# Decoder layer on one core: the front computed in halves of 512 columns, ranks from sign sums, and moves at the ends of batches

**Profiler page.** The page is one execution under the profiler, slowest core; times in us unless marked ns, Lnnn a source line. Parts: engine busy times, 40 slices in busy tenths (PEclk is TensorE's granted clock), DMA queues, the critical chain, the costliest instruction groups (busy, mean ns, idle before and its releaser), DMA issues.

```text
span 274.0 us, 3457 instructions
## 1 busy us (share of the span) xinstructions
PE 232.2 (85%) x1064; PEld 174.1 (64%) x1064; DVE 220.2 (80%) x404; ACT 157.6 (58%) x291; POOL 163.6 (60%) x152
## 2 busy tenths in 40 slices
PE   0896969997968999995998499989797999978973
PEld 0341449564647687674967397867585988867851
DVE  0499999899879889999499867699987599934852
ACT  2555794777565577466535615777467586523530
POOL 3435027689878797869926956476979177412002
PEclk9999875998997977979597799999799999999995
DMA  7990794285436425254212403204050400000001
GB/s 259 380 369 8 131 166 103 67 126 154 126 81 101 118 42 151 51 102 114 43 68 86 120 33 98 57 0 131 24 153 2 117 20 19 0 22 0 20 0 38
DMA packets 21244, 25.37 MB, mean 93 GB/s; under 512 B 1677, under 2 KB 19478, under 8 KB 20968
## 3 DMA queue, kind: packets, MB, share of 16 engines
q1 hardware_dynamic: 20328, 23.98, 34.5%
q10 hardware_dynamic: 898, 1.18, 1.3%
HBM read 23.96 MB, written 1.20 MB: 92 GB/s over the span
## 4 chain that ended last, share of the span: by engine, by line
PE 34%; DVE 14%; issue 5%; ACT 4%; POOL 0%; DVEq 0%; POOLq 0%; ACTq 0%
PE psA L550 4%; PE psA L551 4%; PE psA L555 4%; DVE psS L1018 4%; PE psS L382 4%; DVE prods L1027 3%; PE psS L594 3%; PE psA L548 3%; PE psS L528 2%; PE psS L568 2%; PE psA L419 1%; PE psS L374 1%; ACT L839 1%; PE psS L512 1%; ACT psS L701 1%
## 5 line engine op out<-in xcount | busy, mean ns | idle before, releaser
L1018 DVE TENSOR_TENSOR_SCAN psS<-psS,dBu 128x512 f32<-128x512 f32 x64 | 78.0, 1220 | 7.5 <-ACT psS L701 7.2
L1294 POOL TENSOR_TENSOR dBu<-Bb,du 128x1024 f32<-128x1024 f32 x32 | 75.5, 2361 | 1.4 <-DVE du L998 1.2
L701 ACT ACTIVATE psS<-delta,aneg 128x256 f32<-128x256 f32 x128 | 55.1, 470 | 21.1 <-DVE prods L1027 20.2
L1304 POOL TENSOR_TENSOR psm<-prods 128x512 f32<-128x512 f32 x30 | 38.3, 1275 | 37.0 <-DVE psS L1018 35.8
L1027 DVE TENSOR_TENSOR prods<-psS,Cb 128x512 f32<-128x512 f32 x64 | 43.0, 673 | 0.0
L382 PE MATMUL psS<-psm,s_pkC 128*128 128x256 f32 x120 | 36.5, 435 | 0.0
L382 PEld LDWEIGHTS psS<-psm,s_pkC 128*128 128x128 f32 x120 | 25.3, 223 | 5.1 <-issue 1.6
L1271 POOL TENSOR_SCALAR ve<-mv 128x1 f32<-128x1 f32 (+1 forms) x20 | 4.3, 216 | 35.3 <-DVE mv L1049 24.0
L550 PE MATMUL psA<-ew_hi,x2h 128*128 128x512 f32 x60 | 24.4, 407 | 0.0
L551 PE MATMUL psA<-ew_lo,x2h 128*128 128x512 f32 x60 | 24.1, 402 | 0.0
L555 PE MATMUL psA<-ew_hi,x2l 128*128 128x512 f32 x60 | 19.2, 401 | 0.0
(11 more groups left out here) (197 smaller groups left out, 482.6 us busy)
## 6 DMA issues: line engine op xcount, KB each, us to landing
Bb<-bc_rows SPq DMA_DIRECT2D x16, 512.0 KB, 6.6
Cb<-bc_rows SPq DMA_DIRECT2D x16, 512.0 KB, 5.5
prods<-in_ew SPq DMA_DIRECT2D x2, 512.0 KB, 8.0
s_xT<-in_xT SPq DMA_DIRECT2D x1, 1024.0 KB, 10.3
dBu<-in_ew SPq DMA_DIRECT2D x2, 512.0 KB, 11.1
s_x<-in_x SPq DMA_DIRECT2D x1, 1024.0 KB, 13.1
out<-th SPq DMA_DIRECT2D x8, 128.0 KB, 1.7
s_pkC<-in_pkC ACTq DMA_DIRECT2D x1, 577.5 KB, 4.4
```

What stands on the lines that cost most here:

```text
L701: ins = act.activation(ring(i)[:, h * S:(h + 1) * S], delta[:, e, b * S:(b + 1) * S], ACT.Exp, scale=aneg[:, n:n + 1])
L1018: dve.tensor_tensor_scan(ring(i), ring(i), dBu[:, s % 2, j * 512:(j + 1) * 512], 0.0, ALU.mult, ALU.add).then_inc(scan_ok, 1)
L1294: pool.tensor_tensor(dBu[:, e, :].rearrange("p (j l) -> p j l", j=4), Bb[:, r % 2, :].rearrange("p (j l) -> p j l", j=4), du[:, e, b * S:( ...
L1304: pool.tensor_tensor(psm[:, e, :], prods[:, e, 0:512], prods[:, e, 512:1024], ALU.add).then_inc(psm_ok[e], 1)
```

**Old kernel.**

| | before |
| --- | --- |
| median of 3 runs (lowest to highest) | 275.59 us (273.63 to 277.17) |
| the profiled execution's own time | 275.8 us |
| span of the profiled execution | 274.0 us |
| TensorE matmuls busy | 232.2 us (85%) |
| VectorE busy | 220.2 us (80%) |
| ScalarE busy | 157.6 us (58%) |
| GpSimd busy | 163.6 us (60%) |
| mean granted TensorE clock | 0.9 of full speed |

**Reference program.**

```python
# 1. attention over the kept tokens only (16 heads of 16)
importance = (x @ Wi + bi)[..., 0]                 # (4, 256)
kept = importance > sort(importance, descending)[:, 51]  or among the 32 largest (ties: lower index first)
q = x @ Wq + bq;  k = (x @ Wk + bk) * kept;  v = (x @ Wv + bv) * kept
x1 = layernorm(x + softmax(q k^T / 4) v @ Wo + bo)
# 2. selective state space layer over the context, gated by x1 (256 channels, 16 states)
u = silu(conv4(in_proj_w @ ctx^T) + conv_b)        # (4, 256 channels, 256 tokens)
dt, Bm, Cm = split(x_proj_w @ u)                   # 8, 16, 16 rows
delta = softplus(dt_proj_w @ dt + dt_proj_b)
state = state * exp(delta * A) + (delta * u) * B   # token by token
y = (sum over states of state * C + D * u) * silu(x1)
x2 = layernorm(x1 + y^T)
# 3. top-2 of 8 experts: gates = normalised top-2 softmax(x2 @ router_w + router_b)
out = layernorm(x2 + (sum_e gates_e * gelu(x2 @ expert_w[e] + expert_b[e])) @ out_w + out_b)
```

**Modification.** The front is computed for columns 0 to 511 (batches 0 and 1) and then for columns 512 to 1,023. The first tap of the convolution moves from VectorE to ScalarE (reading the bank of the projection), the other three stay. The softplus of the second half is computed inside the rounds: delta_proj, magnitude and positive part in rounds 0 and 1, its exponential in round 2, its logarithm in round 3, and the step sizes on VectorE in rounds 4 and 5 (batch 2 begins at round 8).

The three comparing passes per tile become one pass on VectorE (equal counts, with 1,024 added to the triangle so that ties and earlier ties come out of one sum) and one Sign pass with an accumulated sum on ScalarE; the ranks and the one-hot selection are made after the first scan. GpSimd takes over the rounding of two quarters of the expert weights and the ones column of the values; those two quarters load into another buffer than the scan inputs. The store of the second half of B and C goes behind the first loads, and skip_sum(0) ahead of the gathering matmuls.

At the ends of batches: sum_paired, router, mix_values, norm2 and logits change places in rounds 8 to 10; in the tail the last direct sum goes ahead of expert_pair(5, 3), gated(3) ahead of half a mix, residual3(4) leaves the loop, and expert_pair(6, 0) is split around the router.

```diff
-        ew_in = [buf[:, q, :] for buf in (prods, dBu) for q in range(2)]
...
-        unused = bdK[:, :, :, :].rearrange("p g h s -> p (g h s)")
+        spare = bdK[:, :, :, :].rearrange("p g h s -> p (g h s)")
+        ew_in = [prods[:, 0, :], prods[:, 1, :], spare[:, TOK:2 * TOK], spare[:, 2 * TOK:3 * TOK]]
+        eq_out = [spare[:, i * S:(i + 1) * S] for i in range(2)]
+        sign_out = [spare[:, (2 + i) * S:(3 + i) * S] for i in range(2)]
...
+            store_bc(0)
             sp.wait_ge(bc_st[0], 16)
             load_b(0)
             load_c(0)
             load_b(1)
             load_c(1)
+            store_bc(1)
...
-            importance(1)
-            pe.wait_ge(L["wq"], 16)
-            queries(0)
-            pe.wait_ge(imp_ok, 2)
-            for t in range(NT):
-                mm = pe.transpose(psA[:, 1, t:t + 1], imp[0:1, t * P:(t + 1) * P], ident[0:1, 0:1])
-            mm.then_inc(impc_mm, 1)
-            queries(1)
             x_proj(0)
-            x_proj(1)
+            importance_turn(0)
             pe.wait_ge(L["dtpT"], 16)
             pe.wait_ge(L["one"], 16)
+            pe.wait_ge(xd_ok, 1)
+            delta_proj(0, 0)
+            delta_proj(1, 0)
+            importance(1)
+            x_proj(1)
+            importance_turn(1)
+            pe.wait_ge(L["wq"], 16)
+            queries(0, 0)
+            queries(1, 0)
             pe.wait_ge(xd_ok, 2)
-            delta_proj(0)
-            delta_proj(1)
-            queries(2)
-            queries(3)
+            delta_proj(0, 1)
+            queries(0, 1)
+            queries(1, 1)
+            pe.wait_ge(delta_ok, 2)
+            pe.wait_ge(diag_ok, 1)
+            skip_sum(0)
...
+            delta_proj(1, 1)
...
             sum_direct(STEPS - 2)
+            sum_direct(STEPS - 1)
             expert_pair(5, 3)
-
-            sum_direct(STEPS - 1)
             y_turns(3)
             gated_sum(5, 2)
             gated_sum(5, 3)
             mixed_turn(5)
             x2_turn(3)
             mixed_proj(5)
-            expert_pair(6, 0)
+            expert_pair(6, 0, 0)
             router(3)
+            expert_pair(6, 0, 1)
...
+            def first_tap(e, n):
+                act.wait_ge(inproj_mm, 2 * n + e + 1)
+                act.activation(xc[:, e, half(n)], conv_in(e, n), ACT.Identity, scale=cwh[:, e * TAPS + 3:e * TAPS + 4],
+                               bias=cwh[:, 2 * TAPS + e:2 * TAPS + e + 1]).then_inc(tap_ok, 1)
...
+            def sign_sum(t):
+
+                act.wait_ge(impc_ok, t // 4 + 1)
+                if t >= 2:
+                    act.wait_ge(sgn_ok, t - 1)
+                act.activation(sign_out[t % 2], imp[:, (t // 2) * S:(t // 2 + 1) * S], ACT.Sign, bias=nimpc[:, t:t + 1],
+                               accum_out=sgn[:, t:t + 1]).then_inc(sgn_ok, 1)
...
+            def magnitude(e, n):
+                act.wait_ge(dt_mm, 2 * n + e + 1)
+                if n == 0:
+                    act.wait_ge(u_ok, e + 1)
+                act.activation(th[:, e, half(n)], delta_in(e) if n == 0 else X, ACT.Abs).then_inc(abs_ok, 1)
+
+            def positive(e):
+
+                act.activation(delta[:, e, half(1)], X, ACT.Relu).then_inc(rel_ok, 1)
+
+            def decayed(e, n):
+                act.wait_ge(abs_ok, 2 * n + e + 1)
+                act.activation(th[:, e, half(n)], th[:, e, half(n)], ACT.Exp, scale=-1.0).then_inc(spe_ok, 1)
+
+            def log_term(e, n):
+                act.wait_ge(spe_ok, 2 * n + e + 1)
+                act.activation(xc[:, e, half(n)], th[:, e, half(n)], ACT.Ln, bias=onescol[:, 0:1]).then_inc(spl_ok, 1)
...
+            first_tap(0, 0)
             weight_high(0)
+            first_tap(1, 0)
             weight_high(1)
-            conv_tanh(0)
+            conv_tanh(0, 0)
+            first_tap(0, 1)
+            conv_tanh(1, 0)
+            first_tap(1, 1)
             act.wait_ge(L["pkC"], 16)
             copy_importance(0)
+            copy_xd(0)
+            conv_tanh(0, 1)
+            bias_high()
+            magnitude(0, 0)
+            conv_tanh(1, 1)
+            magnitude(1, 0)
+            decayed(0, 0)
+            decayed(1, 0)
             copy_importance(1)
-            weight_high(2)
-            copy_q(0)
-            conv_tanh(1)
-            weight_high(3)
-            copy_q(1)
-
-            for n in range(2):
-                act.wait_ge(xdbl_mm, n + 1)
-                cols = slice(n * 512, (n + 1) * 512)
-                act.copy(xd[0:XD, cols], psS[0:XD, n, :]).then_inc(xd_ok, 1)
-
-            act.wait_ge(u_ok, 2)
-            for e in range(2):
-                act.wait_ge(dt_mm, e + 1)
-                act.activation(th[:, e, :], delta_in(e), ACT.Abs).then_inc(abs_ok, 1)
-                act.wait_ge(abs_ok, e + 1)
-                act.activation(th[:, e, :], th[:, e, :], ACT.Exp, scale=-1.0).then_inc(spe_ok, 1)
-            for e in range(2):
-                act.wait_ge(spe_ok, e + 1)
-                act.activation(xc[:, e, :], th[:, e, :], ACT.Ln, bias=onescol[:, 0:1]).then_inc(spl_ok, 1)
-            bias_high()
-            copy_q(2)
-            copy_q(3)
-            act.wait_ge(L["ho"], 16)
-            act.wait_ge(dt_mm, 2)
-            act.copy(ho_r[:, :, :], s_ho[:, :, :]).then_inc(ho_ok, 1)
-            router_high()
+            log_term(0, 0)
+            log_term(1, 0)
+            copy_xd(1)
             act.wait_ge(aneg_ok, 1)
             act.wait_ge(seg_ok, 1)
             exp_unit(0)
+            copy_q(0, 0)
             exp_unit(1)
+            for t in range(NT):
+                sign_sum(t)
             act.wait_ge(seg_ok, 2)
             exp_unit(2)
-            act.wait_ge(xsel_mm, 1)
-            act.wait_ge(spl_ok, 2)
-            sel_in = psA[:, 1, 0:HC * B * SLOTS].rearrange("p (k b s) -> p k b s", k=HC, s=SLOTS)
-            for d in range(2):
-                act.copy(xs[:, :, :, d, :], sel_in)
-                act.copy(occ[:, :, d, :], psA[0:1, 0, 0:B * SLOTS].rearrange("p (b s) -> p b s", s=SLOTS)).then_inc(xs_ok, 1)
+            copy_q(1, 0)
+            copy_q(0, 1)
...
+                if r == 0:
+                    copy_q(1, 1)
+                    magnitude(0, 1)
+                    positive(0)
...
+                    log_term(0, 1)
+                    log_term(1, 1)
...
+                if r == 0:
+                    copy_selected()
+                if r == 1:
+                    magnitude(1, 1)
+                    positive(1)
+                    head_ones()
...
+                if r == 2:
+                    decayed(0, 1)
+                    decayed(1, 1)
+                    router_high()
+                if r == 7:
+                    norm2(0)
                 if r < 15:
                     exp_unit(4 * r + 5)
+                if r == 9:
+                    norm2(1)
...
-            def count(t):
-
-                row, col = imp[:, (t // 2) * S:(t // 2 + 1) * S], impc[:, t:t + 1]
-                tri = c[:, C_TRI + (t % 2) * S:C_TRI + (t % 2 + 1) * S]
-                for i, (op, tot) in enumerate(((ALU.is_ge, cge), (ALU.is_gt, gtc), (ALU.is_equal, eqc))):
-                    n = 3 * t + i
-                    if n >= UNUSED:
-                        dve.wait_ge(count_ok, n - UNUSED + 1)
-                    o = unused[:, (n % UNUSED) * S:(n % UNUSED + 1) * S]
-                    if op != ALU.is_equal:
-                        dve.tensor_scalar(o, row, col, None, op, ALU.add, accum_out=tot[:, t:t + 1]).then_inc(count_ok, 1)
-                    else:
-                        dve.scalar_tensor_tensor(o, row, col, tri, op, ALU.mult, accum_out=tot[:, t:t + 1]
-                                                 ).then_inc(count_ok, 1)
...
+            def equal_sum(t):
+
+                dve.wait_ge(imp_ok, t // 4 + 1)
+                if t >= 2:
+                    dve.wait_ge(eq_ok, t - 1)
+                dve.scalar_tensor_tensor(eq_out[t % 2], imp[:, (t // 2) * S:(t // 2 + 1) * S], impc[:, t:t + 1],
+                                         c[:, C_TRI + (t % 2) * S:C_TRI + (t % 2 + 1) * S], ALU.is_equal, ALU.mult,
+                                         accum_out=eqs[:, t:t + 1]).then_inc(eq_ok, 1)
+
+            def ties():
+
+                dve.wait_ge(eq_ok, NT)
+                link(dve.tensor_scalar(eqt[:, :], eqs[:, :], 1.0 / TIE, ROUND, ALU.mult, ALU.add))
+                link(dve.tensor_scalar(eqt[:, :], eqt[:, :], ROUND, None, ALU.subtract))
+                link(dve.scalar_tensor_tensor(eqb[:, :], eqt[:, :], -TIE, eqs[:, :], ALU.mult, ALU.add))
+
+            def ranks():
+
+                dve.wait_ge(sgn_ok, NT)
+                link(dve.tensor_tensor(gtc[:, :], sgn[:, :], eqt[:, :], ALU.subtract))
+                link(dve.tensor_scalar(gtc[:, :], gtc[:, :], 0.5, S / 2.0, ALU.mult, ALU.add))
+                dve.tensor_tensor(cge[:, :], gtc[:, :], eqt[:, :], ALU.add)
+                link(dve.tensor_tensor(rank[:, :], gtc[:, :], eqb[:, :], ALU.add))
...
```

(137 more changed lines are left out.)

137 lines of the change are left out of this document (65 added, 72 removed).

**Forecast.** VectorE was taken as the bound where the change acts, from first convolution tap to first scan. 275.6 - 6 (round 2) + 2 (delayed softplus) - 2 (tail) was called near 269 us; the forecast was 268.5 us, range 262 to 274.5.

**Effect.** Run time went up by 5.5%.

| | before | changed |
| --- | --- | --- |
| median (lowest to highest of 4 runs) | 276.38 us (273.63 to 277.26) | 293.61 us (289.97 to 296.25) |
| ratio of the changed kernel to the one before | | 1.0553, 95% interval 1.0398 to 1.0708 |
| profiled execution: span, mean granted TensorE clock | 274.0 us, 0.90 | 288.0 us, 0.868 |

The change made the kernel about 5.5% slower.

The account below looks back on a forecast made before the run.

Parts of the forecast that it names:

- TensorE may save about 4 to 7 us of this chain: Gathering, keys, values and scores, 38.4 to 61.4 us before: 4 to 7 us saved, as a 2 us wait and skip_sum(0) leave.
- the gain at round 2: At round 2, the part of the earlier start that survives VectorE's waiting for the scores: taken as 6 us.
- The one-hot selection comes little sooner than 36.2 us: VectorE's selection ahead of the gathering: little sooner than 36.2 us, since it now needs the Sign sums from ScalarE.
- The first scan near 30 us: End of the front on VectorE: first scan near 30 us, 13 us sooner, following one half of the front.
- The softplus and step sizes inside the rounds, "2 us back": Rounds: delayed softplus costs about 2.5 us on VectorE and as much on ScalarE, partly hidden; 2 us lost.
- The tail, 2 us: Tail: one expert bank of about 1.9 us leaves the way to the last gate; with smaller moves 2 us gained.
- Slower if exponentials and logarithms stall the scan ring and the selection comes later: Rounds 0 to 3: stalls and late selection, some 5 us wait at round 2, about 278 us; over 2% slower had 0.05.

**Why the prediction was wrong.**

The main cause of the measured outcome: the change moved skip_sum(0), four dense matmuls, from behind the gathering of the kept tokens to ahead of it. TensorE's granted clock falls to 0.50 during the gathering in both kernels. Before, it was full again as skip_sum(0) ended, at 48.7 us; in the changed kernel it stayed at 0.50 until 75.5 us, the values took 12.4 us instead of 6.7, and VectorE waited 8.5 us for them in round 1. The changed kernel took 1.0553 of the time of the kernel before (median 293.61 us). With skip_sum(0) put back alone it took 1.0238 (282.67 us); with it done a second time behind the gathering, and nothing moved, 1.0211 (280.80 us); and the kernel before with only skip_sum(0) taken from that place took 1.0275 of its own time (284.06 us beside 275.87). The clock thus holds about 9 of the 15 us that were lost.

Point by point:

- **"TensorE may save about 4 to 7 us of this chain: it waited 2 us ahead of the gathering, and skip_sum(0) leaves it. I take 6 us as the gain at round 2."** This step failed. It counted the 2 us of wait and the 2 us of matmuls that leave the path (4 us; for the rest up to 7 no row is named) and took the durations of the other matmuls from the kernel before as if they were theirs for good. Nor did those matmuls free 2 us: they had run while TensorE would have waited for ScalarE's copies of the gathered tokens, and in the changed kernel it stood idle there for 1.43 us. The path from the gathering's first matmul to the first score maximum grew from 23.1 us (38.4 to 61.4) to 31.5 (45.2 to 76.7). The first score maximum came 15.3 us later than before, not 6 sooner. (The prediction's terms, 275.6 - 6 + 2 - 2, make 269.6 and not "near 269"; that is small beside this.)
- **"The one-hot selection comes little sooner than 36.2 us".** It was begun at 41.3 us, and the gathering at 45.2 and not 38.4. The Sign sums were ready at 37.9 us; the selection waited for VectorE's own list, which reached the first scan only at 38.6. The gathering waited for the copies of the queries, which stand on ScalarE among decay factors and Sign passes; the prediction looked at the selection only. The end of the gathering is thus 4.2 us late (50.98 and not 46.75 us), of the 15.3; with the copies and the ranks put forward alone the kernel took 1.0466 of the time of the kernel before (median 290.94 us), some 2 us less than the changed kernel, which the noise does not separate.
- **The first scan near 30 us.** It came at 38.6, 4.5 us sooner than before. VectorE's list still had the second group's step sizes, four of the comparing passes and the tie counts ahead of it, and two small instructions were held up by GpSimd (below). The sign was right, the size was not, and none of it reached round 2.
- **The softplus and step sizes inside the rounds, "2 us back".** From the first score maximum to the last scan the changed kernel took 0.9 us more (173.8 and 172.9). That is a sum: the two rounds with the logarithms and the first deferred step sizes took 4.2 us more, other rounds gave some back. In the kernel with skip_sum(0) put back and the copies and ranks put forward those two rounds took 5.9 us more and the whole stretch 3.8 us; its first score maximum was 3.2 us late, and the tail gave 2.1 us back.
- **The tail, 2 us.** Right: the last scan to the end took 37.5 us and not 39.7.
- **Slower if exponentials and logarithms stall the scan ring and the selection comes later, "about 278 us".** The selection did come later and scans did wait (15.1 us for decay factors in all, 7.2 before). But 8.6 us of these waits, in round 1, stood behind ScalarE's copies of what TensorE made late, and only 2.15 us behind the logarithms; the larger part of the loss, the clock, was not among the ways considered.

The Trainium skill, in "TensorE: Matmul & The Clock Gate", Part 1, says that the throttled clock is the default state and that activity releases it. This case's traces agree that there are two levels, 0.50 and 1.00. But from 62 to 75 us of the changed kernel TensorE was busy 13.0 of 13.0 us by the profile, and the clock was 0.50: there activity did not release it, and the measurement decides.

What stays open: with the clock behind the gathering restored the changed kernel is still about 2% slower than the kernel before (ratios 1.0211 to 1.0238), and putting the copies and ranks forward as well gained nothing that can be told (1.0215). The trace of that last kernel puts the rest into a first score maximum 3.2 us late and into 5.9 us of the two rounds with the deferred softplus, less what the tail and other rounds gave back. In the second of these rounds TensorE waited 3.76 us for ScalarE, behind the logarithms, and its clock fell again (0.66 over the round, 0.91 before). The deferred softplus was not run alone, so this part is not shown.

**What to carry to other kernels.**

A matmul's duration in a profile belongs to the clock at its place. Before moving dense work on TensorE, read the granted clock by stretches on both sides of its old place: moving 2 us of "spare" matmuls away cost about 9 us here. Where several engines wait for TensorE one after another, look at the clock before looking for a late producer. Look also where new work on another engine makes TensorE wait: the deferred logarithms did that, and the clock fell there a second time.

**What the hardware showed beyond that.**

The same run of matmuls mostly kept the clock that it met. Keys and values ran through at 1.00 when they began there (48.7 to 58.1 us of the kernel before) and at 0.50 when they began there (52 to 71 us of the changed kernel), with TensorE busy without a break in the values of both. In one kernel the clock rose among the keys: with skip_sum(0) put back and the copies and ranks put forward it was full at 52.0 us, 1.1 us behind the end of skip_sum(0).

The moment at which the clock fell was not the same for the same instructions. The kernel before and the same kernel with skip_sum(0) behind the values have the same instructions up to the gathering; in the profiled execution of the one the clock fell 0.1 us after the gathering's first matmul, in that of the other 3.1 us, and the first 32 matmuls took 6.92 and 4.19 us. Over the eight kernels it lay between 0.1 and 3.1 us.

Small VectorE instructions can last as long as a GpSimd instruction. The timeline of the changed kernel, the negated importance of 4 columns, one comparing pass, and the two GpSimd products they overlap:

```profile
30.28 2.34 POOL L1415 TENSOR_TENSOR dBu<-Bb,du 128x1024 f32<-128x1024 f32 x1 [6.09 <-DVE du L1088]
...
30.39 2.27 DVE L1043 TENSOR_SCALAR nimpc<-impc 128x4 f32<-128x4 f32 x1
...
34.05 2.35 POOL L1415 TENSOR_TENSOR dBu<-Bb,du 128x1024 f32<-128x1024 f32 x1 [1.42 <-DVE du L1088]
...
34.09 2.59 DVE L1050 SCALAR_TENSOR_TENSOR bdK<-s_ctxT,impc,s_pkC 128x256 f32<-128x256 f32 x1
...
36.61 0.47 DVE L1050 SCALAR_TENSOR_TENSOR bdK<-s_ctxT,impc,s_pkC 128x256 f32<-128x256 f32 x1
```

The 4 columns end at 32.66 us, GpSimd's product at 32.62; the comparing pass takes 2.59 us beside a product and 0.47 without one. Together they add about 4 us (2.1 and 2.1) to VectorE's list ahead of the first scan, an estimate that takes the first for 0.2 us without a product, as the small rank instructions take. The Trainium skill, in "SBUF — State Buffer", section "Who interferes with whom", says that VectorE and GpSimd share a port pair as an exclusive lock, which the one that starts first holds for its whole instruction; the rows agree. The prediction took these passes at the durations they have alone.
